# A graph kernel whose edge rows are gathered once per layer instead of once per pair of row and node block, with a ring of 256 rows in place of 128

## The diff under test

A layer now has one gather per row (1954). Items are pairs of a row and a block in the order in which they occur (1954 + 122 = 2076 per layer), and an item reads the ring place of its row; two neighbouring items may read the same place. Tables made at the start hold, four items to a word, the block (seven bits each), two places to a word (fifteen bits each), and per four items the count of landed chunks that they need. TensorE loads these words into registers and takes shifts and masks of them as addresses and as the value of its wait; its loop is one chunk long. VectorE does the same for blocks. Destinations and weights of the items come from 17 more indirect DMAs at the start, of one row of 256 words per item. SyncE turns eight landing semaphores into one count. The ring has 256 places; it lies where node arrays that the stage doesn't need lie. In the SAGE layers VectorE makes four matrices in one instruction, without a weight. The diff, cut to its core:

```diff
-RING = 128
+RING = 256
-EXTRAS, HEAD = 128, 128
+EXTRAS = BLOCKS - 1
 ITEMS = ROWS + EXTRAS
...
             def gather_chunk(layer, c, q, first=False, n=CH):
...
                 for j in range(n):
                     if j % GROUP == 0:
                         if not first:
-                            pool.wait_ge(bank_done, c * (CH // GROUP) + (layer * GROUPS + j // GROUP + 1 - RING // GROUP))
+                            pool.wait_ge(bank_done, c * (CH // GROUP) + (layer * GROUPS + j // GROUP - BEHIND))
                         pool.sem_inc(paced, 1)
-                    pool.indirect_dma_start(msg[:, q * CH + j, 0:D], None, table[layer],
+                    pool.indirect_dma_start(ring[:, (q * CH + OFFSET + j) % RING, 0:D], None, table[layer],
...
+            def pick_items():
+
+                pool.wait_ge(edges_out, 48)
+                pool.wait_ge(rows_set, 1)
+                pool.sem_inc(paced, 1)
+                for k in range(SETS):
+                    pool.indirect_dma_start(picked[k // 4][:, k % 4, :, :].rearrange("p a e -> p (a e)"), None, edges,
+                                            bass.IndirectOffsetOnAxis(row_of[:, k:k + 1], axis=0)).then_inc(picked_in[k // 4], 16)
...
-                with pool.Fori(1, CHUNKS // RCH) as turn:
+                with pool.Fori(1, RCHUNKS // RCH) as turn:
...
-            def sum_chunk(layer, width, c, q, n=CH):
+            def sum_chunk(layer, width, c, n=CH, sage=False):
...
+                words = nc.values_load_multi_w_load_instructions(
+                    row_regs[0:1, bass.ds(c * (CH // GROUP * 3), n // GROUP * 3)], engines=[mybir.EngineType.PE],
...
+                for k in range(n // GROUP):
+                    need, first, second = words[3 * k:3 * k + 3]
+                    pe.wait_ge(rows_landed, (need & 127) + layer * (RCHUNKS + 1))
+                    pe.wait_ge(added, c * CH + (layer * ITEMS + (k + 1) * GROUP))
+                    pe.wait_ge(hots_ready, c * (CH // GROUP) + (layer * GROUPS + k + 1))
+                    for j in range(GROUP):
+                        two = second if j // 2 else first
+                        place = nc.s_assert_within(two >> 15 if j % 2 else two & 32767, 0, (RING - 1) * (D + 1),
...
-                    mm = nc.tensor.matmul(sums[k][:, j % GROUP * width:(j % GROUP + 1) * width], hot[:, j, :],
-                                          msg[:, q * CH + j, 0:width], start=True, stop=True)
+                        mm = nc.tensor.matmul(sums[k][:, j * width:(j + 1) * width], hot[:, k * GROUP + j, :],
+                                              ring[:, bass.ds(place, width)], start=True, stop=True)
...
-                with pe.Fori(0, CHUNKS // RCH) as turn:
-                    for q in range(RCH):
-                        sum_chunk(layer, width, turn * RCH + q, q)
+                with pe.Fori(0, ICHUNKS) as c:
+                    sum_chunk(layer, width, c)
...
+            def one_hots(h, k):
+
+                four = slice(k * GROUP, (k + 1) * GROUP)
+                return nc.vector.tensor_tensor(hot[:, four, :], iota_p[:, :].unsqueeze(1).to_broadcast([P, GROUP, P]),
+                                               edge_c[:, h, four, 0].unsqueeze(2).to_broadcast([P, GROUP, P]), ALU.is_equal)
...
-                        item_regs[0:1, bass.ds(c * CH + k * LOADS, LOADS)], engines=[mybir.EngineType.DVE],
+                        block_regs[0:1, bass.ds(c * (CH // GROUP), n // GROUP)], engines=[mybir.EngineType.DVE],
...
+                    group = nc.s_assert_within((four >> j % GROUP * BITS) & ((1 << BITS) - 1), 0, BLOCKS - 1,
...
+            def relay(layer, c, q, n=CH):
+                sp.wait_ge(landed[q], (c - q) * (16 * CH // SEMS) + (layer * used(q) + 16 * CH) if n == CH else (layer + 1) * used(q))
+                sp.sem_inc(rows_landed, 1)
```

More of the change, by code:

```diff
@@ L104, in build_program @@
         bias = sb("bias", [1, 2, DB, D])
-        count = sb("count", [P, 2 * EXTRAS])
-        done_by = sb("done_by", [1, EXTRAS])
+        item_i = sb("item_i", [P, SETS], I32)
+        count = sb("count", [P, NB + 1])
+        item_at = sb("item_at", [P, EXTRAS])
         done_by_i = sb("done_by_i", [1, EXTRAS], I32)
[L109 to L118, removed]
+        block_f = sb("block_f", [P, SETS])
+        row_f = sb("row_f", [P, SETS])
+        row_of = sb("row_of", [P, SETS], I32)
+        first_dst = sb("first_dst", [P, SETS])
+        regs_f = sb("regs_f", [P, 3, SETS])
         rstd = sb("rstd", [P, G])
@@ L163, in build_program @@
         rank = hot[:, 4, 0:NB]
+        starts = hot[:, 8, 0:NB]
+        start_i = hot[:, 9, 0:NB].bitcast(I32)
         place = hot[:, 5, 0:1]
@@ L194, in build_program @@
         idx_ready = sem("idx_ready")
-        landed = [sem(f"landed{q}") for q in range(RCH)]
+        landed = [sem(f"landed{q}") for q in range(SEMS)]
+        rows_landed = sem("rows_landed")
+        ones_set = sem("ones_set")
         cols_in = sem("cols_in")
@@ L285, in _ @@
                     sp.dma_start(bias[:, l, g, :], b.rearrange("(r d) -> r d", r=1)).then_inc(par_in, 16)
+            def relay(layer, c, q, n=CH):
+                sp.wait_ge(landed[q], (c - q) * (16 * CH // SEMS) + (layer * used(q) + 16 * CH) if n == CH else (layer + 1) * used(q))
+                sp.sem_inc(rows_landed, 1)
             for l in range(LAYERS):
+                with sp.Fori(0, RCHUNKS // SEMS) as turn:
+                    for q in range(SEMS):
+                        relay(l, turn * SEMS + q, q)
+                for c in range(RCHUNKS // SEMS * SEMS, RCHUNKS):
+                    relay(l, c, c % SEMS)
+                relay(l, RCHUNKS, RCHUNKS % SEMS, n=RTAIL)
                 for q in range(Q):
@@ L310, in _ @@
                 pool.memset(rows[:, a, RSETS - 1, :], fill).then_inc(pads_set, 1)
-            for a, fill in enumerate((0, NOWHERE, 0)):
+            for a, fill in enumerate((NOWHERE, 0)):
                 pool.memset(tail[:, a, :], fill).then_inc(tail_set, 1)
-            pool.memset(nodes[:, XNODES, WHOLE:G, :], 0.0).then_inc(pads_set, 1)
+            pool.memset(xnodes[:, WHOLE:G, :], 0.0).then_inc(pads_set, 1)
             pool.iota(iota_i, [[1, P]], base=0, channel_multiplier=0).then_inc(iota_set, 1)
@@ L346, in gather_chunk @@
             def gather_chunk(layer, c, q, first=False, n=CH):
-                pool.wait_ge(idx_ready, c + (layer * (CHUNKS + 1) + 1))
+                ring = (ring_light if layer < LIGHT else ring_sage).rearrange("p (r d) -> p r d", d=D + 1)
+                at = q % SEMS
+                pool.wait_ge(idx_ready, c + (layer * (RCHUNKS + 1) + 1))
                 if n == CH and not (first and q < IDX - 1):
-                    before = (q + 1 - IDX) % RCH
-                    pool.wait_ge(landed[before], (c + 1 - IDX - before) * (16 * CH // RCH) + (layer * used(before) + 16 * CH))
+                    before = (at + 1 - IDX) % SEMS
+                    pool.wait_ge(landed[before], (c + 1 - IDX - before) * (16 * CH // SEMS) + (layer * used(before) + 16 * CH))
                 if n == CH:
@@ L434, in _ @@
[L434 to L438, removed]
-                nc.tensor.matmul(stage[0][0:EXTRAS, EXTRAS + k:EXTRAS + k + 1], count[:, k * EXTRAS:(k + 1) * EXTRAS], ones[:, 0:1], start=True, stop=True)
-            nc.tensor.matmul(stage[0][0:1, 0:EXTRAS], ones[:, 0:1], count[:, EXTRAS:2 * EXTRAS], start=True, stop=True).then_inc(rows_known, 1)
@@ L464, in sum_layer @@
-            def sum_layer(layer, width):
-                with pe.Fori(0, CHUNKS // RCH) as turn:
-                    for q in range(RCH):
-                        sum_chunk(layer, width, turn * RCH + q, q)
-                for c in range(CHUNKS // RCH * RCH, CHUNKS):
-                    sum_chunk(layer, width, c, c % RCH)
-                sum_chunk(layer, width, CHUNKS, CHUNKS % RCH, n=TAIL)
+            pe.wait_ge(counted, 1)
+            pe.wait_ge(src_tab, 2 * RSETS // 4)
+            nc.tensor.matmul(stage[0][:, 0:EXTRAS], ones[:, :], count[:, 0:EXTRAS], start=True, stop=True).then_inc(rows_known, 1)
@@ new lines, in _ @@
+            pe.wait_ge(regs_ready, 1)
+            for a in range(3):
+                tr = nc.tensor.transpose(stage[2][0:SETS, a * P:(a + 1) * P], regs_f[:, a, :], ident[:, :])
+            tr.then_inc(regs_T, 1)
+            for f in range(FOURS):
+                pe.wait_ge(rel_done, f + 1)
+                if f >= 2:
+                    pe.wait_ge(tab_done, 2 * (f - 1))
+                for k in range(min(4, SETS - f * 4)):
+                    nc.tensor.transpose(sums[f % 2 * 2][:, k * P:(k + 1) * P], dst_rel[:, f * 4 + k, :], ident[:, :])
+                    tr = nc.tensor.transpose(sums[f % 2 * 2 + 1][:, k * P:(k + 1) * P], picked[f][:, k, 1, :].bitcast(F32), ident[:, :])
+                tr.then_inc(rel_T, 1)
@@ L473, in turn_self @@
+            def sum_layer(layer, width):
+                with pe.Fori(0, ICHUNKS) as c:
+                    sum_chunk(layer, width, c)
```

(81 more changed lines are left out.)

343 lines of the change are left out of this document (151 added, 192 removed).

## The program it belongs to

```python
# x: (15625, 64) f32; src, dst: (250000,) int32, dst ascending; edge_weight: (250000,) f32
def _L0_gnn_ref(embedding, edge_index, edge_weight):
    row, col = (edge_index[0], edge_index[1])
    x = embedding
    acc = embedding
    for _ in range(3):
        msgs = edge_weight[:, None] * x[row]
        x = jax.ops.segment_sum(msgs, col, num_segments=15625)
        acc = acc + x
    return acc / jnp.float32(4)

def _sage_conv(h, src, dst, W_self, W_neigh, b, n_nodes):
    agg = jax.ops.segment_sum(h[src], dst, num_segments=n_nodes)
    deg = jax.ops.segment_sum(jnp.ones_like(dst, dtype=h.dtype), dst, num_segments=n_nodes)
    agg = agg / jnp.maximum(deg, 1.0)[:, None]
    return h @ W_self + agg @ W_neigh + b

x = _layernorm(x + _L0_gnn_ref(x, edge_index, edge_weight), axis=-1)
# _L1_gnn_ref: h = relu(_sage_conv(x, ..., 1)); h = _sage_conv(h, ..., 2)
x = _layernorm(x + _L1_gnn_ref(x, src, dst, W_self1, W_neigh1, b1, W_self2, W_neigh2, b2), axis=-1)
```

## Where the time went without the edit

| | |
|---|---|
| median of 3 runs | 15832.21 us |
| profiled execution, its own time | 15843.84 us |
| span of its trace | 15842.0 us |
| TensorE busy (matmul / weight load) | 5369.7 us (34%) / 4822.9 us (30%) |
| VectorE busy | 5653.4 us (36%) |
| GpSimd busy | 10074.3 us (64%) |
| mean busy share of the DMA engines | one to two tenths in nearly every slice |
| granted TensorE clock | 0.504 of full speed |

### Its profile

One profiled execution on the slowest core, in us unless ns is written; L12 is line 12 of the kernel. 1 busy time (PEld: TensorE's weight loads), 2 busy tenths in 40 slices (PEclk: granted clock), 3 DMA queues, 4 the chain that ended last, 5 costly groups with the idle time before them and its releaser, 6 DMA issues. The chain is left out here.

```text
span 15842.0 us, 125380 instructions
## 1 busy us (share of the span) xinstructions
PE 5369.7 (34%) x21827; PEld 4822.9 (30%) x21827; DVE 5653.4 (36%) x23724; ACT 159.2 (1%) x324; POOL 10074.3 (64%) x11144
## 2 busy tenths in 40 slices
PE   2333333323333333233333332333333423333334
PEld 1333333313333323133333332333333323333333
DVE  2333333413333334233333342444444423333334
ACT  0000000000000000000000000000000000000000
POOL 6666666566666665666666646666666466666664
PEclk5555555555555555555555555555555555555555
DMA  2111111111111110111111101110101011111111
GB/s 50 23 22 23 23 23 22 27 23 23 22 23 22 27 22 23 23 23 23 23 23 23 23 26 22 22 22 22 22 22 22 24 23 22 23 23 23 22 23 23
DMA packets 367942, 373.86 MB, mean 24 GB/s; under 512 B 183492, under 2 KB 199115, under 8 KB 366872
## 3 DMA queue, kind: packets, MB, share of 16 engines
q0 software_dynamic: 333184, 341.98, 9.8%
q1 hardware_dynamic: 33542, 23.26, 0.5%
q10 hardware_dynamic: 1170, 8.13, 0.1%
HBM read 352.45 MB, written 23.25 MB: 24 GB/s over the span
## 5 line engine op out<-in xcount | busy, mean ns | idle before, releaser
L359 POOL DMA_INDIRECT msg<-table,index x8328 | 7904.2, 949 | 4100.5 <-issue 2389.2
L459 PE MATMUL sums<-msg,hot 128*128 128x64 f32 (+1 forms) x20820 | 5104.7, 426 | 10200.6 <-DVE hot L826 5751.7
L459 PEld LDWEIGHTS sums<-msg,hot 128*128 128x128 f32 x20820 | 4631.0, 327 | 10681.4 <-DVE hot L826 5894.0
L848 DVE TENSOR_TENSOR nodes<-nodes,sums 128x64 f32 x10410 | 2270.9, 218 | 7228.9 <-issue 6419.9
L826 DVE TENSOR_SCALAR hot<-iota_p,edge_c 128x128 f32<-128x128 f32 x10410 | 4229.6, 407 | 0.2
L359 POOL DMA_INDIRECT msg<-in_x,index x2082 | 1978.2, 950 | 1019.7 <-issue 594.9
L845 DVE TENSOR_TENSOR degree<-degree,sums 128x1 f32 x2082 | 316.0, 152 | 1329.4 <-issue 1118.3
L820 DVE COPY edge_c<-edge_t 128x32 f32 (+1 forms) x655 | 130.6, 199 | 1443.6 <-issue 1228.1
L343 POOL CAST index<-src_t 128x16 int32 (+1 forms) x524 | 121.9, 233 | 342.2 <-DMA table<-nodes 338.4
L394 POOL TENSOR_TENSOR mean<-nodes,rstd 128x256 f32 (+1 forms) x62 | 37.9, 614 | 239.6 <-DVE rstd L932 108.4
L558 ACT ACTIVATE nodes<-zero 128x7936 f32<-128x7936 f32 x4 | 27.3, 6818 | 6098.3 <-DVE nodes L879 3244.5
(11 more groups left out here) (106 smaller groups left out, 402.0 us busy)
## 6 DMA issues: line engine op xcount, KB each, us to landing
msg<-table,index POOLq DMA_INDIRECT x8328
msg<-in_x,index POOLq DMA_INDIRECT x2082
table<-nodes ACTq DMA_DIRECT2D x2, 1536.0 KB
table<-nodes SPq DMA_DIRECT2D x2, 1536.0 KB
table<-nodes ACTq DMA_DIRECT2D x2, 1280.0 KB
table<-nodes SPq DMA_DIRECT2D x2, 1280.0 KB
table<-nodes ACTq DMA_DIRECT2D x2, 768.0 KB
table<-nodes SPq DMA_DIRECT2D x2, 768.0 KB
```

The source lines that it names most:

```text
L359: pool.indirect_dma_start(msg[:, q * CH + j, 0:D], None, table[layer], bass.IndirectOffsetOnAxis(index[:, q % IDX, j:j + 1], axis=0)).then ...
L459: mm = nc.tensor.matmul(sums[k][:, j % GROUP * width:(j % GROUP + 1) * width], hot[:, j, :], msg[:, q * CH + j, 0:width], start=True, stop ...
L848: nc.vector.tensor_tensor(s, s, got[:, 0:D].unsqueeze(1), ALU.add).then_inc(added, 1)
```

## On the chip

Change in run time: -0.41%.

The kernel after the change takes 15768.04 us (median of 8, 15759.97 to 15783.05); in the same series the kernel before takes 15833.07 us (median of 8). The ratio is 0.9959, with a 95% interval of 0.9948 to 0.9970: faster by 65 us, where 793 us were forecast.

A forecast was written before the change was run, and what follows sets the result against it. GpSimd's gathers were taken as the pace, filling 15,003 of 15,842 us; 922 us saved, 25 us for 17 starting gathers and a few for packing gave about 14,940, plus 100 for layer ends: 15,040 us, from 14,830 to 15,750.

The forecast's parts named there:

- Fewer gathers, 922 us saved: GpSimd's gathers: 128 fewer per layer, 640 in all, at 1.44 us each, save 922 us if GpSimd sets the pace.
- The stop of GpSimd is its own, comes per gather, and so costs the same after the change: GpSimd's gathers: about every twentieth is held another 4.3 us, by GpSimd itself, so each gather left out saves 1.44 us.
- the lack of a product that ended at that moment: GpSimd's timeline before: no product frees the place when a stop ends, so the stop was taken as GpSimd's own.
- VectorE's shifts and masks: Per item on VectorE: shifts and masks cost more than the gathers give only if VectorE's sequencer is the pace.
- the rival that ends slower: VectorE's sequencer is the pace: 1,930 us added in three weighted layers, 922 given back, about 16,850 us; slower 0.19.
- Deeper ring, 20 us per layer: Each layer's end: a ring of 256 lets VectorE trail the gathers further, costing 20 us per layer, 100 in all.
- TensorE's place from a register: TensorE's shifts and masks per item: named with VectorE's in the slower case as outweighing the gathers' gain; no separate size.

## Afterwards

### Why the prediction had the direction right and the size wrong

The outcome: 15768 us, 65 us faster (ratio 0.9959); the forecast was 15,040 us. The main cause of the small gain: 640 gathers fewer do save time, but the same change takes nearly all of it back in two places. The gathers that are left cost 1.507 us each instead of 1.454 (520 us over 9770 gathers); and with the new ring and its wait some 122 more items are left in each layer when the last gather has started, so that the time from last gather to last sum rose from 97 to 160 us in a typical layer (345 us over five). 930 us saved, less 520, less 345, is the 65 us measured.

Of the 520 us, VectorE's added shift and mask for each item are shown to cause nearly half: with two block numbers to a word instead of four, and nothing else changed, the kernel after spent 242 us less in its gathers. Another 202 us lie in the first 256 gathers of the layers, where GpSimd now runs some 200 gathers ahead of VectorE and then stands still for 44 us in a typical layer; that the run ahead costs them is not shown, since with the gathers held back early these 256 were faster and the later ones slower by as much. The rest, under 100 us, is open.

Point by point:

- **Fewer gathers, 922 us saved.** Right as a term. In the kernel before, with nothing changed but each sixteenth gather left out (650 in all), the time fell by 846 us.
- **The stop of GpSimd is its own, comes per gather, and so costs the same after the change.** This is the step that failed. It was argued from the profile's "remote" and from the lack of a product that ended at that moment. But in the first 150 us of a layer, with free places, 120 gathers start 1.25 us apart and none stops; from its first stop on GpSimd stays about 130 gathers ahead of the sums (140 after). Its stops are waits for places, and in the kernel after, with more VectorE instructions per item, a gather cost 1.507 us instead of 1.454, 520 us that the sum put at nothing. A part of the step stands: with each sixteenth gather left out, and so 7% more items to a gather, a gather cost 1.45 us as before, and from about the 128th gather of a layer on a gather takes 1.48 us even where places are free and nothing stops it. So the price is not set by VectorE's work alone; what else sets it is open.
- **VectorE's shifts and masks.** They were put into the rival that ends slower (16,850 us), and given no price in the sum. They have one: packed block numbers alone, in the kernel before, cost 208 us (ratio 1.0131); two blocks to a word instead of four, in the kernel after, gave back 203 us. The rival was too dear: it took VectorE for the pace by itself, and the run with fewer gathers and the same work on VectorE was 846 us faster. GpSimd and VectorE hold each other: VectorE crawls while gathers run unbroken (four sums per 20 us at a layer's start) and gets on in bursts of 6 to 11 us around GpSimd's stops.
- **Deeper ring, 20 us per layer.** The mechanism was named, and it was mis-sized: 69 us per layer, 345 in all. The size could have been read from before: its ends took 97 us for about 130 items, so 122 items more are some 90 us at that rate, by an estimate. With the gathers held to 128 items ahead, nothing else changed, the ends were 83 to 105 us again and the time fell by 275 us.
- **TensorE's place from a register.** Replacing the place by a fixed tile, alone, gave nothing: the time rose by some 155 us, nearly all in the first SAGE layer. Why is not known.

With gathers held back, blocks two to a word and a fixed tile for TensorE the time was 15,051 us, 0.9495 of before, close to the 0.9462 of leaving out gathers alone. So what these three parts cost together is nearly all of the missing gain: 735 us of 728. Alone they gave 275, 203 and -155 us, and why they give more together is open. Three other parts of the change were never run alone: SyncE's count of landed chunks, TensorE's shorter loop, and the four matrices in one instruction in the SAGE layers.

Open too is why VectorE's register instructions take 0.70 us through most of the gathers, and 0.04 to 0.13 us for some 6 to 11 us around the end of each stop. An expectation built on 0.70 us per instruction overstated the cost: the packed words in the kernel before should have cost over 500 us by it, and cost 208. The Trainium skill, page "SBUF — State Buffer", section "SBUF: two separate sides", tells of one shared port pair that a GpSimd instruction, or a VectorE one of certain kinds, locks for a whole instruction, while the other blocks. No run here shows that lock: the slow instructions touch registers, not data in SBUF, and VectorE's sums of 128x64 keep their 0.22 us.

### What to carry to other kernels

Before pricing an engine's work by its busy time plus its idle time, find what that idle time waits for: count how far the producer is ahead of the consumer. If the distance stays fixed, the producer is held by the consumer, and whatever is added per item there, even register arithmetic of no visible busy time, belongs in the sum. To learn the producer's own price, look at a stretch where places are free, and at more than its beginning: here a gather took 1.25 us for the first 128 of a layer and 1.48 us for the next hundred. A deeper ring or a looser wait leaves more work behind the last transfer: price it at the rate at which the consumer drains at the end.

### What the runs showed of the hardware that was not expected

- VectorE's register instructions took about 0.70 us each through most of GpSimd's indirect gathers, and 0.04 to 0.13 us for 6 to 11 us around the end of a stop. Data instructions kept their length (0.22 us for a sum of 128x64 in both).
- GpSimd's own gathers start 1.25 us apart for the first 128 of a layer, and then, with places still free, 23 to 24.5 us for each 16 (1.48 us each in the kernel after), with idle time that ended with no wait that the profile shows.
- One kernel ran at two granted TensorE clocks with the same time: the kernel after took 15779.9 us at a mean of 0.503 of full speed (nearly all of it at the lower level, 1.2 GHz) and 15771.6 us at a mean of 0.901. TensorE's clock is not the pace here.
- With GpSimd's loop over 256 places the instruction queue moved 212 packets (1.73 MB) instead of 32, some eight in each turn of the loop; most gathers around those loads still started 1.25 us apart.
